# A two-layer attention network: the mix of the branches two score tiles earlier in a step, its VectorE operations spread, and the numerators' copy behind the second exponential

**Trace summary.** The page is one execution under the profiler, slowest core; times in us unless marked ns, Lnnn a source line. Parts: engine busy times, 40 slices in busy tenths (PEclk is TensorE's granted clock), DMA queues, the critical chain, the costliest instruction groups (busy, mean ns, idle before and its releaser), DMA issues.

```text
span 894.7 us, 15583 instructions; the slowest of 8 cores (892.6 to 894.7 us)
## 1 busy us (share of the span) xinstructions
PE 835.6 (93%) x6100; PEld 381.7 (43%) x6100; DVE 652.4 (73%) x1190; ACT 534.6 (60%) x896; POOL 527.6 (59%) x321
## 2 busy tenths in 40 slices
PE   5899999899999999999989999998999999999997
PEld 2344465443333333334654435654333333333464
DVE  8678555788898889835677874568898889885543
ACT  6377633466676667675646774334766666667633
POOL 7422333289889888973310323344989888988400
PEclk9699999889999999999999999997999999999999
DMA  5000010000000000000000000000000000000001
GB/s 112 0 1 1 1 24 1 1 1 2 1 1 2 14 1 2 2 1 12 13 23 13 1 1 0 1 1 1 2 2 1 1 2 1 1 2 2 1 12 36
DMA packets 3449, 6.63 MB, mean 7 GB/s; under 512 B 1200, under 2 KB 1456, under 8 KB 3376
## 3 DMA queue, kind: packets, MB, share of 16 engines
q1 hardware_dynamic: 3152, 5.60, 2.8%
q10 hardware_dynamic: 224, 0.04, 0.0%
HBM read 3.54 MB, written 2.10 MB: 6 GB/s over the span
## 4 chain that ended last, share of the span: by engine, by line
PE 74%; DVE 12%; ACT 7%; issue 4%; POOL 2%; DMA 0%; ACTq 0%; DVEq 0%; POOLq 0%
PE work L658 29%; PE acc L658 29%; PE ring L658 15%; DVE mx L1489 5%; ACT probs L1247 4%; DVE mx L1545 1%; ACT x_in L1214 1%; DVE y_pad L1615 1%; POOL duos L607 1%; DVE c_pad L1618 1%; DVE keys L1760 1%; PE acc L992 1%; DVE pooled L1752 0%; DMA wi<-in_w_in 0%; DVE pooled L1524 0%
## 5 line engine op out<-in xcount | busy, mean ns | idle before, releaser
L1247 ACT ACTIVATE probs<-work 128x512 f32<-128x512 f32 x512 | 280.0, 598 | 127.4 <-PE work L658 123.9
L658 PE MATMUL acc<-probs,pt_ct 64*64 64x512 f32 x2048 | 289.7, 602 | 2.3 <-ACT probs L1247 0.6
L1489 DVE TENSOR_REDUCE mx<-ring 128x1 f32<-128x512 f32 x360 | 235.7, 680 | 65.0 <-PE ring L658 63.3
L607 POOL TENSOR_TENSOR duos<-probs 128x1024 f32<-128x1024 f32 x90 | 211.9, 2355 | 68.4 <-ACT probs L1247 51.6
L658 PE MATMUL work<-x_in,keys 64*64 64x512 bf16 x1024 | 169.6, 387 | 14.9 <-ACT probs L1247 12.5
L658 PE MATMUL ring<-keys,x_in 64*64 64x512 bf16 (+1 forms) x656 | 132.8, 398 | 8.4 <-DVE mx L1489 6.7
L1489 DVE TENSOR_REDUCE mx<-work 128x1 f32<-128x512 f32 x152 | 103.2, 679 | 14.4 <-PE work L658 13.7
L658 PEld LDWEIGHTS work<-x_in,keys 64*64 64x64 bf16 x1024 | 57.0, 107 | 126.0 <-ACT probs L1247 69.2
L658 PEld LDWEIGHTS acc<-probs,pt_ct 64*64 64x64 f32 x2048 | 83.4, 133 | 34.8 <-ACT probs L1247 23.4
L1545 DVE TENSOR_REDUCE mx<-ring 128x1 f32<-128x512 f32 x116 | 76.2, 687 | 17.8 <-PE ring L658 17.1
L658 PE MATMUL work<-y_pad,w 128*128 128x512 f32 x288 | 85.6, 432 | 2.2 <-DVE y_pad L1598 2.2
(11 more groups left out here) (180 smaller groups left out, 1089.5 us busy)
## 6 DMA issues: line engine op xcount, KB each, us to landing
x_in<-in_x SPq DMA_DIRECT2D x8, 256.0 KB, 4.4
out<-quads SPq DMA_DIRECT2D x16, 128.0 KB, 2.4
pc<-in_w_c SPq DMA_DIRECT2D x1, 576.0 KB, 5.6
pc<-in_w_c2p SPq DMA_DIRECT2D x1, 288.0 KB, 6.5
pc<-in_w_c2c SPq DMA_DIRECT2D x1, 288.0 KB, 7.2
idn<-in_ident SPq DMA_DIRECT2D x1, 64.0 KB, 5.5
wi<-in_w_in ACTq DMA_DIRECT2D x1, 32.0 KB, 4.1
proj_v<-in_w_v SPq DMA_DIRECT2D x2, 16.0 KB, 4.1
```

Of the source, the lines that this page charges most:

```text
L607: nc.gpsimd.tensor_tensor(duos[:, :, :], *halves, ALU.add).then_inc(duo_ready, 1)
L658: return nc.tensor.matmul(o, a, r, start=start, stop=stop)
L1247: nc.scalar.activation(probs[:, t % 8, :], score_bank(c, t), ACT.Exp).then_inc(exp_done, 1)
L1489: v.tensor_reduce(mx[:, par, lt, kc:kc + 1], bank, AX.X, ALU.max).then_inc(max_done, 1)
```

**Starting point.**

| what | value |
|---|---|
| time, median of 3 runs | 896.6 us (896.4 to 976.59) |
| the profiled execution's own time | 896.53 us |
| its span, slowest of 8 cores | 894.7 us (892.6 to 894.7) |
| PE (TensorE) busy | 835.6 us, 93% |
| DVE busy | 652.4 us, 73% |
| ACT busy | 534.6 us, 60% |
| POOL (GpSimd) busy | 527.6 us, 59% |
| chain that ended last | PE 74%, DVE 12%, ACT 7%, issue 4%, POOL 2% |

**Computes.**

```python
# layer 0 (x: 16 images, 64 channels, 64 x 64)
theta = w_theta @ x                      # 8 x 4096
phi, g = maxpool2(w_phi @ x), maxpool2(w_g @ x)   # 8 x 1024, 32 x 1024
x = gamma * w_o @ (g @ softmax(theta.T @ phi).T) + x
# layer 1
p = bn_relu(conv3x3(x, w_pam1));  c = bn_relu(conv3x3(x, w_cam1))
p = gamma_pa * (v @ softmax(q.T @ k).T) + p       # 4096 queries, 4096 keys
c = gamma_ca * (softmax(max(cc) - cc) @ c) + c    # cc = c @ c.T, 64 x 64
p = bn_relu(conv3x3(p, w_pam2));  c = bn_relu(conv3x3(c, w_cam2))
out = w_out @ (p + c) + b_out
```

**Modification.** Three orders change. TensorE's mix comes after 19 score tiles of a step (the tile numbered 18), not after 21. DVE's residual comes after 19 maxima, not 21; its channel split after 22, not 24; its position split after 24, not 25. ACT rounds the mix after 20 exponentials, not 22, and copies the numerators after two exponentials, not one. In the last step of an image TensorE's and ACT's orders change alike; DVE's stays. The planner deals out the ring's banks by the new string.

```diff
-PE_STEP1 = ("P1 x x p x x x w x w x x w x S x w A x x w x T x w x x w x x w x x w x m x w x x w x x w x x w "
+PE_STEP1 = ("P1 x x p x x x w x w x x w x S x w A x x w x T x w x x w x x w x m x w x x w x x w x x w x x w "
              "r x x w")
-ACT_STEP1 = "e k e e e e e e e e e e e e e e e e e e e e e y e e e e e e e e r e e"
-DVE_STEP1 = "u u k u u u u u u u u n0 u c u u n1 u n2 u n3 u u u u u u a u u u z u y u u f u u u u u"
+ACT_STEP1 = "e e k e e e e e e e e e e e e e e e e e e y e e e e e e e e e e r e e"
+DVE_STEP1 = "u u k u u u u u u u u n0 u c u u n1 u n2 u n3 u u u u a u u u z u u y u u u f u u u u u"
-PE_LAST1 = ("P1 x x p x x x w x w x x w x S x w A x x w x T x w x x w x x w x x w x m x w x x w x x w x x w "
+PE_LAST1 = ("P1 x x p x x x w x w x x w x S x w A x x w x T x w x x w x x w x m x w x x w x x w x x w x x w "
              "x x w")
-ACT_LAST1 = "e k e e e e e e e e e e e e e e e e e e e e e y e e e e e e e e e e"
+ACT_LAST1 = "e e k e e e e e e e e e e e e e e e e e e y e e e e e e e e e e e e"
 DVE_LAST1 = "k q1 n0 n1 n2 q3 n3 a q5 y q7"
```

More of the change, by code:

```diff
@@ L122 @@
 RINGS0 = [plan_ring0(b) for b in range(B)]
-PE_STEP1 = ("P1 x x p x x x w x w x x w x S x w A x x w x T x w x x w x x w x x w x m x w x x w x x w x x w x x w "
+PE_STEP1 = ("P1 x x p x x x w x w x x w x S x w A x x w x T x w x x w x x w x m x w x x w x x w x x w x x w x x w "
              "r x x w")
-ACT_STEP1 = "e k e e e e e e e e e e e e e e e e e e e e e y e e e e e e e e r e e"
-DVE_STEP1 = "u u k u u u u u u u u n0 u c u u n1 u n2 u n3 u u u u u u a u u u z u y u u f u u u u u"
-PE_LAST1 = ("P1 x x p x x x w x w x x w x S x w A x x w x T x w x x w x x w x x w x m x w x x w x x w x x w x x w "
+ACT_STEP1 = "e e k e e e e e e e e e e e e e e e e e e y e e e e e e e e e e r e e"
+DVE_STEP1 = "u u k u u u u u u u u n0 u c u u n1 u n2 u n3 u u u u a u u u z u u y u u u f u u u u u"
+PE_LAST1 = ("P1 x x p x x x w x w x x w x S x w A x x w x T x w x x w x x w x m x w x x w x x w x x w x x w x x w "
              "x x w")
-ACT_LAST1 = "e k e e e e e e e e e e e e e e e e e e e e e y e e e e e e e e e e"
+ACT_LAST1 = "e e k e e e e e e e e e e e e e e e e e e y e e e e e e e e e e e e"
 DVE_LAST1 = "k q1 n0 n1 n2 q3 n3 a q5 y q7"
```

**Predicted.** A TensorE-VectorE handover was taken as the bound, VectorE pacing after the sum of quads. At most 0.28 us plus about 0.1 us per step, over 16 steps 1.6 to 6.4 us, turned 896.6 into 894.0 us, range 888.0 to 898.5.

**Outcome.** The kernel needs nearly the same time, 0.21% less.

The median went from 896.58 us to 895.02 us. The ratio is 0.9979, with a 95% interval of 0.9972 to 0.9987: the kernel is faster by 0.2%, some 1.9 us by the ratio. The medians are over all runs, and the ratio leaves out those in which the cores of one die show a lower clock. The profiled execution took 894.81 us; its cores span 890.2 to 893.0 us.

The account below looks back on a forecast made before the run.

Parts of the forecast that it names:

- The copy of numerators behind the second exponential: ACT's order: TensorE's 0.77 us wait for the exponential goes, but VectorE's numerators leave only about 0.1 us won per step.
- The mix and the splits: Second-layer attention steps: moving mix, residual, rounding and splits takes no operation out; wins at most 0.28 us per step.
- the 0.28 us: VectorE's idle time before the residual, the only idle time in the stretch that the mix could bring.
- reorders a full VectorE queue: its sum stays: VectorE, never idle while TensorE loses time around the splits, keeps its total work; at most 0.28 us per step.
- The rival: Ring and copy cost 14 x 0.4 us, less 2 us: 900 us; no own chance, slower by over 2% 0.01.
- a ring dealt out anew: TensorE has two banks instead of three ahead of VectorE; a further VectorE gap of 0.3 us per step.
- a late copy: Copy of numerators late by 0.1 us where its wait is shorter than the exponential.
- The sum: Both gains together: 0.1 to 0.4 us per step, 1.6 to 6.4 us over 16 steps, low half likeliest.

**Why the time came in the forecast range, and where two terms were wrong.**

The main cause of the measured 0.2% is a gain of 0.58 us in each of steps 1 to 5 of an image (29.80 to 29.22 us from copy to copy). More than half of it is given back in the image's last two steps, which became 0.50 and 1.09 us longer. With the orders of those two steps put back the kernel took 890.98 us, against 895.02 changed and 896.38 before. The gain comes from TensorE: before, it was held up for 0.73 us in each step, waiting for a maximum, and reached the row of maxima (its matmuls that lay out the next step's maxima as a row) 0.54 us after VectorE was ready for it; in the changed kernel that is 0.05 us.

**The copy of numerators behind the second exponential: the mechanism was right.** The forecast said that TensorE's 0.77 us wait for an exponential would go, and that the next weighted sum would still need VectorE's numerators, so that only about 0.1 us remained. The trace shows the wait of 0.77 us turned into one of 0.88 us for `wnum`, and the weighted sum starts 1.46 us after the copy where it started 1.45 us after it. With the copy's move alone the kernel took 896.19 against 896.38 us. The 0.1 us was nothing. The Trainium skill, "PSUM — Partial Sum Buffer", section "Engine vs sequencer instructions", says that matmuls start and complete in program order. This trace agrees: a wait taken away ahead of one matmul was met again by the next that had a wait of its own.

**The mix and the splits: the bound was wrong.** The forecast held that VectorE is never idle from the sum of quads to the row of maxima but for 0.28 us, so that reordering its queue could win at most that. It won 0.58 us, and the 0.28 us had little to do with it: the wait ahead of the residual is still 0.20 us. The step that failed is that the change "reorders a full VectorE queue: its sum stays" and so can win no more than that queue's idle time. VectorE's queue was full, but the step does not end with it. It ends at TensorE's row of maxima, which needs both VectorE's last maximum and TensorE's own work ahead of it. Before, VectorE was ready at 261.39 us and the row started at 261.93, since TensorE had been released late and had two pairs of weighted sums to do. In the changed kernel the row starts 0.05 us after VectorE is ready. Counted from the step's copy, VectorE was ready at 25.32 us before and is at 25.23 now; the row moved from 25.86 to 25.28. The new order mainly removed TensorE's late release, and hardly moved VectorE's own end.

**Neither part of the move won by itself.** With the mix early but only one maximum between the splits, the step was 29.80 us and the kernel took 901.54 us. With the splits two maxima apart but the mix left at its place, the step was 29.80 us and the kernel took 898.05 us. The changed kernel has both and has 29.22 us. In the late order the row again waited 0.54 us behind a ready VectorE; in the early one with close splits it was VectorE that came late, at 25.74 us. That the splits' early place is what the late order lacked is argued, not shown. The Trainium skill, "Perfetto Trace Analysis", section "Optimization Strategy", says that the same gap repeating on the engine that should be saturated can mean too few buffers for the next tile. What the traces here show agrees with it as far as it goes: TensorE's 0.73 us gap repeats in each of steps 1 to 5, waiting for a bank of the ring. More banks were not tried.

**The last two steps: a missing term.** The forecast multiplied one saving by sixteen steps. In an image's last step VectorE's order was not changed, and its normalisation is ready no earlier. TensorE reaches the mix two tiles sooner and waits 1.38 us for it instead of 0.30. With TensorE's and ACT's orders of that step put back, it went from 26.62 to 25.54 us and the kernel took 892.08 us. The step before it took 28.86 us, and 28.35 with its old orders, so its own orders cost 0.5 us. The units of maxima end after 26 tiles there. With the channel split after 24 maxima nothing that TensorE still needs stands behind it; after 22, TensorE's weight loads wait 0.41 and 0.46 us for maxima behind it. With the channel split alone moved, to 23 maxima, that step took 28.95 us and a load waited 0.81 us. The position split started after these waited-for maxima in both kernels, so it isn't the cause.

**The rival was not seen.** The forecast's way to a slower time was a ring dealt out anew that costs 0.3 us per step, and a late copy. In steps 1 to 5 neither shows: all became shorter, and the copy, which had waited 0.72 us in each, starts without a wait and comes 3.9 us after the row of maxima as before. Only the image's step before the last loses, 0.5 us, with TensorE waiting there for maxima.

**The sum.** The forecast was 2.6 us won, by 0.1 to 0.4 us over sixteen steps. Steps 1 to 7 show 2 x (5 x 0.58 - 0.50 - 1.09) = 2.6 us, and the whole 1.6 to 1.9. The forecast time of 894.0 us was 1.0 us off, but that was luck, as two errors stood against each other: a gain put at 2.6 us where ten steps brought 5.8, and a loss of 3.2 us that was left out. The remaining 0.7 to 1.0 us lies outside these steps and is not placed; the moment at which a core reaches its first copy differs by 2 us between the cores of one execution.

**What to carry to other kernels.**

When an engine's queue is full, ask not only whether its sum of work changes but where it releases the other engine, and how much in-order work that one still has before the point where both must meet. Two extra operations in a stream that drains a shallow ring may be worth spacing out: here, with the mix holding one of three banks, one maximum between them stopped TensorE and two did not, but only together with an earlier place in the step. Other spacings were not tried. When one order serves several steps, read the first and last step apart: a step that lacks part of the work, or keeps its old order on one engine, can turn the same move into a loss.

**What the runs showed that had not been expected.**

One token moved by one place in VectorE's order (the position split after 23 maxima, not 24) cost 901.54 - 895.02 = 6.5 us, more than three times the whole change's gain.

Three different orders gave the same step of 29.80 us: the kernel before, the early mix with close splits, and the late mix with splits apart. In each the row of maxima stood about 25.86 us after the copy. TensorE's waits were different in number and size (one of 0.73 us, one of 0.82 us, two of 0.51 us), and the step was the same to 0.01 us. Why the three agree so closely no run shows.
